# Marks of the last two weight groups on the pool engine, with two buffers of marks

## The edit

`low_group` of groups 13 and 14 is called by the pool engine behind its work of the last two steps of stage d, and no longer by VectorE in stage e. `g_neg` has two buffers, so the marks of group g wait for the rounding of group g - 2. To make room, `g_abs`, which nothing reads, is stored in bytes, and two regions of the on-chip memory begin some hundred bytes earlier. Seventeen signals of stage a share their semaphore with a signal of stage f, which counts on from there.

```diff
-    B_AT, F_AT = C_AT + 19 * 1024, C_AT + 30 * 1024
+    B_AT, F_AT = C_AT + 18560, C_AT + 29376
...
-    g_neg = f_shelf.put("g_neg", [P, 2, WE], BF16)
-    g_abs = f_shelf.put("g_abs", [P, 2, WE], BF16)
+    g_neg = f_shelf.put("g_neg", [P, 2, 2, WE], BF16)
+    g_abs = f_shelf.put("g_abs", [P, 2, WE], U8)
...
     def low_group(dve, g):
 
-        w = g_ring[:, g % SLOTS, :, :]
+        w, neg = g_ring[:, g % SLOTS, :, :], g_neg[:, g % 2, :, :]
         dve.wait_ge(g_limits.sem, g_limits.at(g, 1))
-        if g > 0:
-            dve.wait_ge(g_wt_ready.sem, g_wt_ready.at(g, 0))
+        if g > 1:
+            dve.wait_ge(g_wt_ready.sem, g_wt_ready.at(g - 1, 0))
         if g < C_GROUPS:
-            ins = dve.tensor_scalar(g_neg[:, :, :], w, c_ws[:, 6, g:g + 1], None, ALU.is_lt)
+            ins = dve.tensor_scalar(neg, w, c_ws[:, 6, g:g + 1], None, ALU.is_lt)
         else:
             for k in range(2):
                 m = 2 * (g - C_GROUPS) + k
-                ins = dve.tensor_scalar(g_neg[:, k, :], w[:, k, :], f_ws[:, 2, m:m + 1], None, ALU.is_lt)
+                ins = dve.tensor_scalar(neg[:, k, :], w[:, k, :], f_ws[:, 2, m:m + 1], None, ALU.is_lt)
         ins.then_inc(g_neg_done.sem, 1)
...
-        ins = dve.scalar_tensor_tensor(to, w, limit, g_neg[:, k, :], ALU.is_gt, ALU.subtract)
+        ins = dve.scalar_tensor_tensor(to, w, limit, g_neg[:, g % 2, k, :], ALU.is_gt, ALU.subtract)
...
-        gate_ready, wvg_ready, vbd_zeroed = signal("a_gate_ready"), signal("a_wvg_ready"), signal("a_vbd_zeroed", 2)
+        gate_ready, wvg_ready, vbd_zeroed = shared("gate_ready_lg_psum", 1, 1), shared("wvg_ready_lg_in", 1, 1), shared("vbd_zeroed_oc_ready", 2, 1)
...
                 if not (b >= B - AHEAD):
                     query_sum(b + AHEAD, (s + AHEAD) // BT % 2, (s + AHEAD) % BT)
+                if b >= B - 2:
+                    low_group(eng, D_MEANS[b])
...
-            round_group(dve, D_MEANS[B - 2])
+            for k in range(2):
+                round_half(dve, D_MEANS[B - 2], k)
             step(0, prev=False, more2=False)
             step(NT - 1, more=False, more2=False)
-            low_group(dve, D_MEANS[B - 1])
             round_half(dve, D_MEANS[B - 1], 0)
             scaled(NT - 1)
             round_half(dve, D_MEANS[B - 1], 1)
             added(NT - 1)
```

More of the change, by code:

```diff
@@ L18 @@
 I32 = mybir.dt.int32
+U8 = mybir.dt.uint8
 ALU = mybir.AluOpType
@@ L177, in put @@
         def put(self, name, shape, dt=F32):
-            at, width = self.top, 2 if dt == BF16 else 4
+            at, width = self.top, {BF16: 2, U8: 1}.get(dt, 4)
             self.top = at + (int(np.prod(shape[1:])) * width + 31) // 32 * 32
@@ L368, in adapter_attention @@
         q_w_loaded, k_w_loaded = signal("a_q_w_loaded", 16), signal("a_k_w_loaded", 16 * 2)
-        gate_ready, wvg_ready, vbd_zeroed = signal("a_gate_ready"), signal("a_wvg_ready"), signal("a_vbd_zeroed", 2)
-        vt_psum, vt_ready = signal("a_vt_psum"), signal("a_vt_ready")
+        gate_ready, wvg_ready, vbd_zeroed = shared("gate_ready_lg_psum", 1, 1), shared("wvg_ready_lg_in", 1, 1), shared("vbd_zeroed_oc_ready", 2, 1)
+        vt_psum, vt_ready = shared("vt_psum_lg_exp", 1, 1), shared("vt_ready_nx_ready", 1, 1)
         xn_ready, xT_psum, xT_ready = shared("xn_ready", 1, NT), shared("xT_psum", 1, NT), shared("xT_ready", 1, NT)
-        qk_psum, rope_done = shared("qk_psum", 1, NT), signal("a_rope_done", 2)
-        vs_psum, vs_ready = signal("a_vs_psum"), signal("a_vs_ready")
+        qk_psum, rope_done = shared("qk_psum", 1, NT), shared("rope_done_share_ready", 2, NT)
+        vs_psum, vs_ready = shared("vs_psum_chosen", 1, NT), shared("vs_ready_rank_step", 1, NT)
         rope_link = chain("a_rope_link", 4)
@@ L377, in adapter_attention @@
         vb_loaded = [shared(f"vb_loaded{j}", 16 * 4, B // 2) for j in range(2)]
-        self_copied = signal("a_self_copied", 2)
-        k_psum, k_out = shared("k_psum", 2, B), signal("a_k_out", 2)
+        self_copied = shared("self_copied_up_psum", 2, B)
+        k_psum, k_out = shared("k_psum", 2, B), shared("k_out_rg_done", 2, B)
         v_psum, v_out = shared("v_psum", 1, B), shared("v_out", 1, B)
-        score_psum, max_ready, self_out = shared("score_psum", 4, B), shared("max_ready", 4, B), signal("a_self_out", 4)
+        score_psum, max_ready, self_out = shared("score_psum", 4, B), shared("max_ready", 4, B), shared("self_out_sq_done", 4, B)
         exp_done, self_sub, self_exp = shared("exp_done", 4, B), shared("both_self_sub_v_psum", 1, B), shared("both_self_exp_v_ready", 1, B)
@@ L386, in adapter_attention @@
         t_psum, t_out = shared("t_psum", 4, B), shared("t_out", 4, B)
-        pra_ready = signal("a_pra_ready")
-        st_psum, st_out, r_psum, r_out = shared("both_st_psum_o_ready_kn_out", 1, B), signal("a_st_out"), signal("a_r_psum"), signal("a_r_out")
-        pv_psum, st_done, w_done, o_out = (shared("pv_psum", 2, B), signal("a_st_done"), signal("a_w_done"),
+        pra_ready = shared("pra_ready_a_done", 1, B)
+        st_psum, st_out, r_psum, r_out = shared("both_st_psum_o_ready_kn_out", 1, B), shared("st_out_max_done", 1, B), shared("r_psum_size_done", 1, B), shared("r_out_q_done", 1, B)
+        pv_psum, st_done, w_done, o_out = (shared("pv_psum", 2, B), shared("st_done_nh_done", 1, B), shared("w_done_hT_psum", 1, B),
                                            shared("o_out", 1, B))
@@ L2519, in experts @@
         xn_ready, xT_psum, xT_ready = shared("xn_ready", 1, NT), shared("xT_psum", 1, NT), shared("xT_ready", 1, NT)
-        lg_psum, lg_in, lg_exp = signal("f_lg_psum"), signal("f_lg_in"), signal("f_lg_exp")
-        nx_ready, nxT_psum, nxT_ready = signal("f_nx_ready"), shared("nxT_psum", 1, NT), shared("nxT_ready", 1, NT)
+        lg_psum, lg_in, lg_exp = shared("gate_ready_lg_psum", 1, NT), shared("wvg_ready_lg_in", 1, NT), shared("vt_psum_lg_exp", 1, NT)
+        nx_ready, nxT_psum, nxT_ready = shared("vt_ready_nx_ready", 1, NT), shared("nxT_psum", 1, NT), shared("nxT_ready", 1, NT)
         link, plink, slink = chain("f_link", 5), chain("f_plink", 4), chain("f_slink", 7)
-        oc_ready, share_ready, chosen, rank_step = signal("f_oc_ready"), signal("f_share_ready"), signal("f_chosen"), signal("f_rank_step", 5)
+        oc_ready, share_ready, chosen, rank_step = shared("vbd_zeroed_oc_ready", 1, NT), shared("rope_done_share_ready", 1, NT), shared("vs_psum_chosen", 1, NT), shared("vs_ready_rank_step", 5, NT)
         nxf_ready, kf_ready = shared("both_hs_in_u_done_nxf_ready", 1, NT), shared("both_hs_done_kn_ready_kf_ready", 1, NT)
         PAIRS = NE // 2
-        up_psum, rg_done, sq_done, a_done = (signal("f_up_psum", NE), signal("f_rg_done", NE), signal("f_sq_done", NE),
-                                             signal("f_a_done", NE))
+        up_psum, rg_done, sq_done, a_done = (shared("self_copied_up_psum", NE, NT), shared("k_out_rg_done", NE, NT), shared("self_out_sq_done", NE, NT),
+                                             shared("pra_ready_a_done", NE, NT))
         elink = chain("f_elink", 2 * PAIRS * NT)
-        max_done = signal("f_max_done", PAIRS)
-        size_done, q_done, magic_ready = signal("f_size_done", PAIRS), signal("f_q_done", PAIRS), signal("f_magic_ready")
-        nh_done, hT_psum, hT_ready, y_psum, y_out = (signal("f_nh_done", PAIRS), signal("f_hT_psum", PAIRS),
+        max_done = shared("st_out_max_done", PAIRS, NT)
+        size_done, q_done, magic_ready = shared("r_psum_size_done", PAIRS, NT), shared("r_out_q_done", PAIRS, NT), signal("f_magic_ready")
+        nh_done, hT_psum, hT_ready, y_psum, y_out = (shared("st_done_nh_done", PAIRS, NT), shared("w_done_hT_psum", PAIRS, NT),
                                                      signal("f_hT_ready", PAIRS), shared("y_psum", PAIRS, NT),
```

## The computation

```python
def weight_quant(w):
    scale = 1.0 / jnp.maximum(jnp.mean(jnp.abs(w)), EPS)
    return jnp.clip(jnp.round(w * scale), -1.0, 1.0) / scale
...
x = x + _L1_xattn_ref(_layernorm(x, axis=-1), ctx_2048, ...)   # the latent attention
x = x + _L1_attn_ref(_layernorm(x, axis=-1), ...)              # the second head attention
x = x + _L1_ffn_ref(_layernorm(x, axis=-1), ...)               # the experts
```

## The kernel as it stood

| What | Before |
|---|---|
| time, median of 3 runs | 395.27 us (394.81 to 397.13) |
| the profiled execution: its time, its span on the slowest core | 393.86 us, 391.8 us |
| spans of the 8 cores | 386.8 to 391.8 us |
| VectorE (DVE) busy in the span | 281.4 us (72%) |
| pool engine (POOL) busy in the span | 113.8 us (29%) |
| 64 to 70 us, within stage a: DVE busy, POOL busy | 5.42 us, 0.43 us |
| 274 to 296 us, the end of stage d: DVE busy, POOL busy | 4.78 us, 1.81 us |
| 296 to 333 us, stage e: DVE busy, POOL busy | 32.95 us, 18.04 us |

### Profiler output for the unedited kernel

The page is one execution under the profiler, slowest core; times in us unless marked ns, Lnnn a source line. Parts: engine busy times, 40 slices in busy tenths (PEclk is TensorE's granted clock), DMA queues, the critical chain, the costliest instruction groups (busy, mean ns, idle before and its releaser), DMA issues.

```text
span 391.8 us, 6206 instructions; the slowest of 8 cores (386.8 to 391.8 us)
## 1 busy us (share of the span) xinstructions
PE 289.8 (74%) x2040; PEld 208.1 (53%) x2045; DVE 281.4 (72%) x715; ACT 209.9 (54%) x523; POOL 113.8 (29%) x142
## 2 busy tenths in 40 slices
PE   1778999787967576876585688779768786748744
PEld 0676767566645454734373466567546664224323
DVE  1336688999794778779466999596406998496983
ACT  2117767477841144366123555796862752387982
POOL 1100272862711010111233444311103850532110
PEclk9989999999995597589567969699898969887998
DMA  7995111443002599320230144440000000000000
GB/s 177 253 239 176 32 29 31 139 139 110 8 21 88 173 330 282 111 104 6 55 99 0 29 134 134 136 132 6 0 2 0 12 15 6 0 1 2 1 13 13
DMA packets 21282, 31.73 MB, mean 81 GB/s; under 512 B 13506, under 2 KB 14980, under 8 KB 19204
## 3 DMA queue, kind: packets, MB, share of 16 engines
q1 hardware_dynamic: 19524, 18.77, 18.1%
q10 hardware_dynamic: 1728, 12.58, 9.3%
HBM read 30.52 MB, written 0.26 MB: 79 GB/s over the span
## 4 chain that ended last, share of the span: by engine, by line
DVE 38%; PE 32%; issue 11%; ACT 9%; DMA 6%; POOL 2%; ACTq 1%; SPq 0%; DVEq 0%; POOLq 0%
DMA g_ring<-in_g_w 4%; DVE f_wt L304 3%; PE ps L758 3%; PE ps L777 3%; DVE a_nm L632 2%; DVE d_qs L1819 2%; DVE f_ams L2761 2%; PE ps L808 2%; DMA a_wqk<-in_a_wqk 2%; PE ps L1993 2%; PE ps L861 2%; PE ps L827 2%; PE ps L2850 2%; ACT g_abs L251 2%; DVE d_st L1853 2%
## 5 line engine op out<-in xcount | busy, mean ns | idle before, releaser
L522 ACT ACTIVATE a_pr<-ps,a_nm 128x257 f32<-128x257 f32 x64 | 29.8, 477 | 14.9 <-DVE a_nm L632 14.9
L251 ACT ACTIVATE g_abs<-g_ring 128x1024 bf16<-128x1024 f32 x30 | 31.3, 1049 | 4.3 <-DVE c_wt L304 3.5
L304 DVE SCALAR_TENSOR_TENSOR f_wt<-g_ring,f_ws,g_neg 128x1024 bf16<-128x1024 f32 x24 | 31.0, 1312 | 0.3
L1755 ACT ACTIVATE d_pr<-d_st,d_nm 128x257 f32<-128x257 f32 x32 | 16.0, 501 | 25.8 <-DVE d_nm L1857 25.8
L1971 PE MATMUL ps<-d_kc,d_qc 128*128 128x257 f32 x64 | 22.4, 482 | 4.5 <-POOL d_qc L1674 3.2
L157 POOL TENSOR_TENSOR rstd_all<-std_all,neg_half 128x2 f32<-128x2 f32 x6 | 4.3, 718 | 71.5 <-DVE std_all L150 71.5
L2850 PE MATMUL ps<-f_wt,f_nxT 128*128 128x512 bf16 x61 | 18.4, 435 | 6.9 <-DVE f_act L2740 4.9
L640 DVE COPY a_pT<-ps 128x512 f32<-128x512 f32 x32 | 21.1, 684 | 2.6 <-PE ps L827 2.6
L632 DVE TENSOR_REDUCE a_nm<-ps 128x2 f32<-128x514 f32 x32 | 21.8, 683 | 0.0
L827 PE MATMUL ps<-ident,a_pr 128*128 128x128 f32 x128 | 19.8, 278 | 0.5 <-DVE a_pT L640 0.5
L287 POOL TENSOR_SCALAR g_neg<-g_ring,c_ws 128x2048 bf16<-128x2048 f32 x3 | 16.3, 5442 | 9.4 <-DVE c_wt L304 9.4
(11 more groups left out here) (358 smaller groups left out, 830.9 us busy)
## 6 DMA issues: line engine op xcount, KB each, us to landing
g_ring<-in_g_w ACTq DMA_DIRECT2D x12, 1024.0 KB, 5.5
g_ring<-in_g_w SPq DMA_DIRECT2D x3, 1024.0 KB, 4.8
a_cT<-in_ctx SPq DMA_DIRECT2D x8, 257.0 KB, 4.2
d_cT<-in_ctx SPq DMA_DIRECT2D x8, 257.0 KB, 3.9
d_wo<-in_d_wo SPq DMA_DIRECT2D x1, 2048.0 KB, 13.2
a_wqk<-in_a_wqk SPq DMA_DIRECT2D x2, 512.0 KB, 7.6
d_wuq<-in_d_wuq SPq DMA_DIRECT2D x1, 768.0 KB, 5.7
b_wqk<-in_b_wqk SPq DMA_DIRECT2D x1, 512.0 KB
```

The costliest lines, as they stand in the source:

```text
L251: act.activation(g_abs[:, k, :], g_ring[:, g % SLOTS, k, :], ACT.Abs, accum_out=g_asum[:, 2 * g + k:2 * g + k + 1]).then_inc(g_abs_sum.sem, 1)
L304: ins = dve.scalar_tensor_tensor(to, w, limit, g_neg[:, k, :], ALU.is_gt, ALU.subtract)
L522: ins = act.activation(pr[j][:, g, :], ps[:, S_BANK[u % 2] + k, S:LK], ACT.Exp, bias=nm[j][:, g:g + 1], accum_out=ssum[j][:, 0, g:g + 1])
L1755: ins = act.activation(pr[j][:, g, :], st[u][:, k, :], ACT.Exp, bias=nm[u][:, k:k + 1], accum_out=sm[j][:, g:g + 1])
```

## Forecast, written ahead of the run

The prediction took VectorE to bound the kernel around the change, busy almost without a gap in the head attention. Its sum was 395.27 − 0.7 − 0.7 − 0.1 = about 393.8 us, with a range of 392.2 to 395.4 us.

## Measured

The edit cost 1.4% of the run time.

| | Changed kernel | Kernel before | Ratio, 95% interval |
|---|---|---|---|
| first comparison | 401.47 us (400.63 to 406.89) | 395.04 us | 1.0145 [1.0087, 1.0203] |
| repeated beside each other, 12 and 17 runs | 398.94 us (396.24 to 401.71) | 395.05 us | 1.0091 [1.0057, 1.0125] |

What follows compares the result with a forecast made beforehand.

Steps and rivals of the forecast that it cites:

- the third term of the sum: First attention: the second buffer lifts the pool's 3.64 us wait for the rounding, gaining 0 to 0.5 us.
- Taking both groups of marks from VectorE in the head attention: Head attention: marks of groups 13 (1.86 us) and 14 (1.41 us) leave VectorE, each worth about 0.7 us.
- The pool's 11.3 us of marks at the end of the latent attention: Pool engine marks both groups in some 11 us of idle time, done by 289 us, with no wait for them.
- The way to the other side: Pool's marks slow VectorE through shared memory access, last two steps and first attention, some 3 us together: about 396.8 us.

## Looking back

### Why the prediction was wrong

**The outcome.** The forecast was 393.8 us, with a range of 392.2 to 395.4 us, hardly a change from 395.27 us. The kernel became slower by 0.9% (398.94 us beside 395.05 us, ratio 1.0091 [1.0057, 1.0125]; 1.0145 [1.0087, 1.0203] in the first comparison). The main cause: the second buffer of marks lets the pool engine start the marks of weight groups 1 and 2 in the first attention (stage a) nearly 6 us sooner, and there its one long instruction holds up a small VectorE operation, a maximum over 128 x 8 numbers with two inputs from on-chip memory. The maximum takes 1.7 us instead of 0.17 us in one batch, and 0.7 to 2.4 us in the next. Three batch periods, each the time from one of the core's eight batches to the next, grew together from 35.6 us to 39.1 us by the median of the cores. With the old wait put back in the first attention alone, the kernel took 394.32 us, 0.9963 of the kernel before; with the marks of groups 0 to 2 cut into two instructions of half the length, started just as early, 393.33 us, 0.9961.

**The step that failed** is the third term of the sum: that the lifted wait in the first attention is worth 0 to 0.5 us of gain (0.1 us in the sum), since the pool's work for the next batch comes sooner. It cost 3.0 us on cores where TensorE kept its clock behind the second held maximum, and up to 5.5 us where the clock fell there (periods of 13.5, 13.3 and 11.75 to 14.25 us against 11.9, 11.5 and 12.2). The prediction read the pool's wait as lost time of the pool engine. What the wait did was to place the marks in a stretch where VectorE reads at most one input from on-chip memory, for 3.97 us in the batch of group 1 on the slowest core.

**Who is held, and how long.** The maximum ended 3.72 to 3.75 us after the start of every 2048-element marking that it met, whenever it came itself. VectorE's maximum with one input just before it (0.41 us) and its reductions out of TensorE's memory (0.68 us) kept their times beside the same marks. The Trainium skill, page "SBUF — State Buffer", section "Who interferes with whom", says that a VectorE instruction with two SBUF inputs contends with a GpSimd instruction that reads SBUF (SBUF is the on-chip memory, GpSimd the pool engine). The Trainium skill says on the same page, section "Summary: rules for kernel authors", that of two such instructions the later one blocks until the first is through. The trace agrees on which operations meet, and on both directions: with the marks in halves, the pool's two pieces took 6.54 us instead of 5.7 us when the rounding came between them. It differs in the length: the hold ends 3.73 us into an instruction that the profile shows for 5.43 us. Spans of the pool engine are rough in the profile, so the runs leave open whether the hold or the instruction ends early.

**The amplifier.** A hold of 1.5 us cost more than 1.5 us on some cores. Behind the first held maximum TensorE idled for 2.6 us where it had idled for 1.0 us, and behind the second for 1.6 to 3.3 us where it had idled for 0.8 us. On most cores its granted clock, 1.00 through these batches before, then fell to 0.50 for a few us. Behind the first one this cost nothing that shows: the second period is 13.3 us on every core, with the drop or without, as the maximum then comes later and is held for less. Behind the second one the third period is 11.8 us on the eight cores of the two profiles that kept 1.00 there, and 12.8 to 14.25 us on the eight where it fell. Idleness alone did not decide which cores these are, since one that idled for 3.2 us kept its clock. What does was not found, and the cost of the clock is read from the profiles; no run changed the clock by itself.

**The terms that held.** Taking both groups of marks from VectorE in the head attention was put at 0.7 us twice, the rest turning into waits. The waits are there, 2.19 us for the scores and 0.82 us for the product. The stage became 0.8 us shorter on the slowest core (36.00 to 35.17 us), 0.7 to 1.2 us by the medians of the four profiles with this part of the change, so the sign was right, and the size came to half or more. On the slowest core the first group gave 0.4 us (VectorE began on the scores 8.71 us after the stage's normalization instead of 9.12 us) and the second 0.5 us. One reason for the first is that the scores themselves came later: 8.68 us after the normalization instead of 8.47 us. The pool's 11.3 us of marks at the end of the latent attention were waited for by nothing, and that stage kept its length (104.1 us, 104.3 before, by the medians).

**The way to the other side** had been named: that the pool's marks slow VectorE through shared memory access, in the latent attention and in the first one, for some 3 us. In the first attention that is what happened; in the latent attention it did not. It was given no chance of its own: its 396.8 us lay outside the range, and slower by over 1% was put at 0.03. It was given too little weight, because the row of the marks was read as a price of the pool engine alone, and the 1.74 us of the same maximum beside the first group's marks, which stood in the trace of before, was not looked for.

### What to carry to other kernels

A wait of a side engine can be what keeps two engines out of each other's way. Before lifting it, look in the trace for the operations of the other engine beside which the work will land, and compare their longest time with their median (here 1.74 us and 0.17 us in the kernel before). If work on the pool engine must run beside VectorE operations with two inputs from on-chip memory, cut it into short instructions. And a change with two parts deserves one timing of each: with the old wait put back in the first attention the rest of the change gained about 1.5 us, and the second buffer of marks that came with it hid this.

### What the runs showed of the hardware that had not been expected

The hold of a two-input VectorE operation by the pool engine's marks is constant from the start of the marks, not from the arrival of the one that is held: 3.72 to 3.75 us for 2048 elements a partition, for arrivals between 1.36 and 3.0 us. For 1024 elements it was over by 1.36 us at the latest, although the profile shows 2.84 us for such an instruction. So the last 1.7 us that the profile gives to the long instruction, and at least the last 1.5 us of the short one, held nobody; a short multiplication of the pool engine, 0.63 us from 77.62 us in the kernel before, held the same maximum to its end at 78.27 us. Nor does a hold always cost what it lasts: without the one of 1.7 us beside the first group's marks, which the kernel before has too, that batch period was 0.13 us shorter.
